# Scores of the last attention stage as four 32-row products over a ring of three bank pairs, with reciprocals on GpSimd

**Profile.** How to read it: one execution, slowest core, us unless ns; L and a number is a source line. 1 busy time by engine, 2 the same in 40 slices (tenths; PEclk the granted TensorE clock), 3 DMA queues, 4 the chain that set the end, 5 groups by cost and what they waited for, 6 DMA issues and landing times.

```text
span 449.3 us, 10266 instructions
## 1 busy us (share of the span) xinstructions
PE 379.7 (85%) x3220; PEld 280.6 (62%) x3220; DVE 328.0 (73%) x1021; ACT 294.5 (66%) x1281; POOL 213.3 (47%) x223
## 2 busy tenths in 40 slices
PE   3459697978998879999436999999999999999972
PEld 1225363647887768888324676666777776666651
DVE  4767887985556887777642677777778777777875
ACT  3058785876235345555111699999999999999881
POOL 7947959620026667777642333333333333333323
PEclk9598796999899999999655799999999999999997
DMA  8905455300000000000000000000000000000001
GB/s 300 374 9 180 144 170 145 108 0 3 1 1 0 2 1 0 1 3 0 0 1 0 2 1 1 2 2 2 1 2 2 2 1 2 3 1 2 8 13 30
DMA packets 10901, 17.14 MB, mean 38 GB/s; under 512 B 736, under 2 KB 8032, under 8 KB 10720
## 3 DMA queue, kind: packets, MB, share of 16 engines
q1 hardware_dynamic: 10848, 16.49, 11.1%
HBM read 15.96 MB, written 0.52 MB: 37 GB/s over the span
## 4 chain that ended last, share of the span: by engine, by line
PE 42%; DVE 3%; issue 2%; POOL 2%; ACT 1%; DVEq 0%; POOLq 0%; ACTq 0%
PE ps L737 11%; PE ps L724 10%; PE ps L799 6%; PE ps L761 3%; PE ps L771 3%; PE ps L763 3%; PE ps L762 3%; PE ps L769 2%; PE ps L781 1%; POOL big_c L425 1%; PE ps L661 0%; DVE nmax L1319 0%; POOL big_b L451 0%; DVE big_a L1344 0%; DVE nmr_l L1305 0%
## 5 line engine op out<-in xcount | busy, mean ns | idle before, releaser
L961 ACT ACTIVATE big_c<-ps,nmax 128x128 f32<-128x128 f32 x384 | 135.1, 395 | 8.8 <-DVE nmax L1319 8.8
L961 ACT ACTIVATION_READ_ACCUMULATOR big_c<-ps,nmax 128x1 f32 x384 | 90.8, 237 | 0.0
L1319 DVE TENSOR_REDUCE nmax<-ps 128x4 f32<-128x512 f32 x96 | 61.8, 686 | 32.5 <-PE ps L737 32.5
L451 POOL TENSOR_TENSOR big_b<-big_a,half 128x512 f32<-128x512 f32 x48 | 49.9, 1040 | 59.4 <-DVE big_a L1344 59.4
L724 PE MATMUL ps<-ident,big_c 128*128 128x128 f32 x384 | 60.3, 280 | 0.0
L849 ACT ACTIVATE big_c<-big_a,nmax 128x128 f32<-128x128 f32 x128 | 49.6, 389 | 15.8 <-DVE nmax L1037 15.4
L737 PE MATMUL ps<-big_b,big_a 64*128 64x512 f32 x192 | 55.7, 658 | 0.0
L724 PEld LDWEIGHTS ps<-ident,big_c 128*128 128x128 f32 x384 | 42.6, 141 | 10.4 <-ACT big_c L961 10.0
L521 PE MATMUL ps<-big_b,nodesT 128*128 128x512 f32 x64 | 37.0, 695 | 14.1 <-DVE big_b L1074 14.0
L444 POOL COPY rrow<-rden 128x128 f32<-128x128 f32 x48 | 13.9, 289 | 69.2 <-DVE rden L1329 69.2
L799 PEld LDWEIGHTS ps<-big_d,v 128*32 128x32 f32 x768 | 18.1, 109 | 36.6 <-issue 36.6
(11 more groups left out here) (176 smaller groups left out, 858.5 us busy)
## 6 DMA issues: line engine op xcount, KB each, us to landing
big_a<-in_fside SPq DMA_DIRECT2D x16, 512.0 KB, 4.3
wd<-in_wd SPq DMA_DIRECT2D x6, 512.0 KB, 5.7
wb<-in_wb SPq DMA_DIRECT2D x1, 2052.0 KB, 15.0
x_all<-in_x SPq DMA_DIRECT2D x1, 512.0 KB, 3.5
ctxT<-in_ctxT SPq DMA_DIRECT2D x1, 512.0 KB, 4.3
rows<-in_rows SPq DMA_DIRECT2D x1, 512.0 KB, 5.5
out<-wb SPq DMA_DIRECT2D x8, 64.0 KB, 1.6
wa<-in_wa SPq DMA_DIRECT2D x1, 320.0 KB, 4.7
```

The lines of the kernel that those rows point to most:

```text
L451: pool.tensor_tensor(km3[:, i % 3, :, :], qk[:, b, 1, :].unsqueeze(1).to_broadcast([E, H3 // 2, T]), half3[:, :].unsqueeze(2).to_broadcast ...
L961: act.activation(p3[:, i % 2, 4 * k + h, :], ps[:, score_bank(i) + k, 128 * h:128 * h + 128], ACT.Exp, bias=nmax3[:, i % 2, 4 * k + h:4 * ...
L1319: dve.tensor_reduce(nmax3[:, i % 2, 4 * k:4 * k + 4], ps[:, score_bank(i) + k, :].rearrange("p (h k) -> p h k", k=T), AX_X, ALU.max, negat ...
```

**Old kernel.**

| what | before |
|---|---|
| time, median of 3 runs | 451.09 us (448.5 to 452.06) |
| the profiled execution: its time, its span | 451.06 us, 449.3 us |
| TensorE busy | 379.7 us (85%) |
| VectorE busy | 328.0 us (73%) |
| ScalarE busy | 294.5 us (66%) |
| GpSimd busy | 213.3 us (47%) |

**Task.**

```python
def _mha(q, k, v, wq, wk, wv, wo):
    B, S, d = q.shape
    dh = d // H
    qh = (q @ wq).reshape(B, S, H, dh)
    kh = (k @ wk).reshape(B, S, H, dh)
    vh = (v @ wv).reshape(B, S, H, dh)
    scores = jnp.einsum('bqhd,bkhd->bhqk', qh, kh) / jnp.sqrt(jnp.asarray(dh, q.dtype))
    attn = jax.nn.softmax(scores, axis=-1)
    ctx = jnp.einsum('bhqk,bkhd->bqhd', attn, vh).reshape(B, S, d)
    return ctx @ wo
nodes = {-1: inputs}
lind = 0
for c in range(NUM_NOD):            # 6 nodes
    nsrc = min(c + 1, MAX_PREV)     # MAX_PREV is 5
    snode = c - nsrc
    eq, ek, ev = (lind + nsrc - 1, lind, lind + nsrc // 2)
    in_q, in_k, in_v = (c - 1, snode, snode + nsrc // 2)
    q = ew[c, 0] * (nodes[in_q] @ We[eq] + be[eq])
    k = ew[c, 1] * (nodes[in_k] @ We[ek] + be[ek])
    v = ew[c, 2] * (nodes[in_v] @ We[ev] + be[ev])
    o = _mha(q, k, v, Wq[c], Wk[c], Wv[c], Wo[c])
    nodes[c] = act_w[c] * o + q
    lind += nsrc
out = nodes[NUM_NOD - 1]
return _layernorm(out, ln_g, ln_b)
```

**Modification.** The keys are masked for two heads instead of four (`pair3`), and the scores of an item are four products over 32 rows of 256 columns each instead of two over 64 rows of 512. Banks 0 to 5 form three pairs. The scores of an item take two pairs, and its turned probabilities go into the second of these. TensorE turns all eight heads at once, issues the output product ahead of the projections, and the scores ahead of the transpose of the reciprocals. The reciprocals are a power of -1 on GpSimd instead of a reciprocal on VectorE. The broadcast reciprocals are copied from PSUM by ScalarE for even items and by VectorE, behind the maxima, for odd ones.

```diff
+        def first_pair(i):
+            return 2 * i % 3
+
+        def second_pair(i):
+            return (2 * i + 1) % 3
+
+        def score_at(i, h):
+
+            pair = first_pair(i) if h < 4 else second_pair(i)
+            return 2 * pair + h // 2 % 2, 128 * (h % 2)
...
+            pool.tensor_tensor(pair3[:, :], half3[:, 0:2], half3[:, 2:4], ALU.add).then_inc(s["half_ready"], 1)
...
             def nodes(at):
                 if (i := at(4)) is not None:
+                    pool.wait_ge(s["d_exp"], 8 * i + 8)
+                    pool.tensor_tensor(rden3[:, i % 2, :], den3[:, i % 2, :], minus_one[:, :],
+                                       ALU.pow).then_inc(s["d_rden"], 1)
                     pool.wait_ge(s["d_rden"], i + 1)
...
-                        pool.wait_ge(s["d_s_ps"], 2 * (i - 2))
+                        pool.wait_ge(s["d_s_ps"], 4 * (i - 2))
                     pool.tensor_tensor(km3[:, i % 3, :, :],
-                                       qk[:, b, 1, :].unsqueeze(1).to_broadcast([E, H3 // 2, T]),
-                                       half3[:, :].unsqueeze(2).to_broadcast([E, H3 // 2, T]),
+                                       qk[:, b, 1, :].unsqueeze(1).to_broadcast([E, 2, T]),
+                                       pair3[:, :].unsqueeze(2).to_broadcast([E, 2, T]),
                                        ALU.mult).then_inc(s["d_km"], 1)
...
             def nodes(at):
                 def turn(i, k):
-                    pe.wait_ge(s["d_exp"], 8 * i + 4 * k + 4)
-                    if i >= 1:
-                        pe.wait_ge(s["d_pT_act" if k else "d_pT_dve"], i)
+                    pe.wait_ge(s["d_exp"], 8 * i + 8)
                     for h in range(4):
-                        last = pe.transpose(ps[:, 4 + k, 128 * h:128 * h + 128], p3[:, i % 2, 4 * k + h, :],
-                                            ident[:, :])
+                        last = pe.transpose(ps[:, 2 * second_pair(i) + k, 128 * h:128 * h + 128],
+                                            p3[:, i % 2, 4 * k + h, :], ident[:, :])
                     last.then_inc(s["d_pT_ps"], 1)
 
-                def scores(i, bank, before):
+                def scores(i):
 
                     c, b = ITEMS[i]
                     pe.wait_ge(s["d_km"], i + 1)
-                    if before >= 0:
-                        pe.wait_ge(s["d_exp"], 8 * before + 8)
-                    if bank:
+                    if i >= 1:
+                        pe.wait_ge(s["d_exp"], 8 * (i - 1) + 4)
+                    if i >= 2:
+                        pe.wait_ge(s["d_pT_dve"], i - 1)
+                        pe.wait_ge(s["d_pT_act"], i - 1)
+                    else:
                         pe.wait_ge(s["n_xnT"], NB)
-                    for k in range(2):
-                        pe.matmul(ps[:, bank + k, :], qk[64 * k:64 * k + 64, b, 0, :],
-                                  km3[64 * k:64 * k + 64, i % 3, :, :],
+                    for j in range(4):
+                        bank, _ = score_at(i, 2 * j)
+                        pe.matmul(ps[:, bank, 0:256], qk[32 * j:32 * j + 32, b, 0, :],
+                                  km3[32 * j:32 * j + 32, i % 3, :, :],
                                   start=True, stop=True).then_inc(s["d_s_ps"], 1)
 
                 back = at(4)
...
                 if back is not None:
                     turn(back, 0)
+                    turn(back, 1)
...
+                if (i := at(5)) is not None:
+                    c, b = ITEMS[i]
+                    (sq, _, _), _ = node_sources(c)
+                    pe.wait_ge(s["f_wres"], 1)
+                    pe.matmul(ps[:, 6, 384:512], wres[:, c, :], nodesT[:, sq, b, :], start=True, stop=False)
+                    pe.wait_ge(s["d_ctxn"], i + 1)
+                    pe.matmul(ps[:, 6, 384:512], wo3[:, c, :], ctxn[:, i % 2, :], start=False,
+                              stop=True).then_inc(s["d_o_ps"], 1)
                 if (i := at(0)) is not None:
...
                     pe.matmul(ps[:, 6, 256:384], nodesT[:, sv, b, :], wf[:, c, 2, :], start=True,
                               stop=True).then_inc(s["d_proj_ps"], 1)
-                if (i := at(5)) is not None:
-                    c, b = ITEMS[i]
-                    (sq, _, _), _ = node_sources(c)
-                    pe.wait_ge(s["f_wres"], 1)
-                    pe.matmul(ps[:, 6, 384:512], wres[:, c, :], nodesT[:, sq, b, :], start=True, stop=False)
-                    pe.wait_ge(s["d_ctxn"], i + 1)
-                    pe.matmul(ps[:, 6, 384:512], wo3[:, c, :], ctxn[:, i % 2, :], start=False,
-                              stop=True).then_inc(s["d_o_ps"], 1)
-                if back is not None:
-                    turn(back, 1)
+                if (i := at(2)) is not None:
+                    scores(i)
 
                 if back is not None:
...
                         pe.wait_ge(s["d_ctxn"], back)
                     pe.transpose(ps[:, 7, 128:256], rrow[:, back % 2, :], ident[:, :]).then_inc(s["d_r_ps"], 1)
...
-                if (i := at(2)) is not None and not (early and step < EARLY):
-                    scores(i, score_bank(i), i - 1 if i < EARLY - 2 else i - 2)
                 if back is not None:
                     b = back % NB
                     pe.wait_ge(s["d_pT_dve"], back + 1)
...
                     for h in range(4):
-                        act.activation(p3[:, i % 2, 4 * k + h, :],
-                                       ps[:, score_bank(i) + k, 128 * h:128 * h + 128], ACT.Exp,
+                        bank, col = score_at(i, 4 * k + h)
+                        act.activation(p3[:, i % 2, 4 * k + h, :], ps[:, bank, col:col + 128], ACT.Exp,
...
-                    act.activation(p3T[:, 4:8, :], ps[:, 5, :], ACT.Copy).then_inc(s["d_pT_act"], 1)
+                    act.activation(p3T[:, 4:8, :], ps[:, 2 * second_pair(i) + 1, :], ACT.Copy).then_inc(s["d_pT_act"], 1)
...
-                if (i := at(4)) is not None:
+                if (i := at(4)) is not None and i % 2 == 0:
                     act.wait_ge(s["d_r_ps"], i + 1)
                     act.activation(r_bc[:, i % 2, :], ps[:, 7, 128:256], ACT.Copy).then_inc(s["d_r"], 1)
...
                 if back is not None:
-                    dve.wait_ge(s["d_exp"], 8 * back + 8)
-                    if back >= 2:
-                        dve.wait_ge(s["d_rrow"], back - 1)
-                    dve.reciprocal(rden3[:, back % 2, :], den3[:, back % 2, :]).then_inc(s["d_rden"], 1)
                     dve.wait_ge(s["d_pT_ps"], 2 * back + 1)
...
-                if (i := at(2)) is not None and not (early and step < EARLY):
-                    maxima(i)
+                if (i := at(2)) is not None:
+                    for k, pair in enumerate((first_pair(i), second_pair(i))):
+                        dve.wait_ge(s["d_s_ps"], 4 * i + 2 * k + 2)
+                        dve.tensor_reduce(nmax3[:, i % 2, 4 * k:4 * k + 4].rearrange("p (j h) -> p j h", h=2),
+                                          ps[:, 2 * pair:2 * pair + 2, 0:256].rearrange("p j (h k) -> p j h k", k=T),
+                                          AX_X, ALU.max, negate=True).then_inc(s["d_max"], 1)
...
+                if back is not None and back % 2:
+                    dve.wait_ge(s["d_r_ps"], back + 1)
+                    dve.tensor_copy(r_bc[:, back % 2, :], ps[:, 7, 128:256]).then_inc(s["d_r"], 1)
                 if back is not None:
                     dve.wait_ge(s["d_pv_ps"], back + 1)
```

More of the change, by code:

```diff
@@ L114, in xattn_ffn_kernel @@
         half3 = sb("half3", [128, H3 // 2])
+        pair3 = sb("pair3", [128, 2])
         minus_half = sb("minus_half", [128, NB])
@@ L117, in xattn_ffn_kernel @@
         half_am = sb("half_am", [T, T])
+        minus_one = half_am[:, 0:H3]
         pad_all = sb("pad_all", [T, NB, T])
@@ L206, in xattn_ffn_kernel @@
         v3 = sb("v3", [T, NB, 2 * VW3])
-        km3 = part(flat_b, 0, 3, H3 // 2, T)
+        km3 = part(flat_b, 0, 3, 2, T)
         nmax3 = sb("nmax3", [T, 2, H3])
@@ L248, in xattn_ffn_kernel @@
         NLAG = 3
-        AFTER = {}
-        EARLY = 0
         def turn_slots(n):
@@ L273, in over_items @@
                 step(lambda k, t=t: t - k if 0 <= t - k < NI else None)
-        def score_bank(i):
-            return 0 if i <= EARLY - 3 else 2 * ((i - EARLY + 3) % 2)
+        def first_pair(i):
[5 more added lines that the diff above has]
+            return 2 * pair + h // 2 % 2, 128 * (h % 2)
         def to_finish(at, k):
@@ L340, in _ @@
                                ALU.add).then_inc(s["half_ready"], 1)
+            pool.wait_ge(s["half_ready"], 1)
+            pool.tensor_tensor(pair3[:, :], half3[:, 0:2], half3[:, 2:4], ALU.add).then_inc(s["half_ready"], 1)
             pool.wait_ge(s["a_veps"], 1)
@@ L462, in _ @@
             each_batch(attn0, 2, {NB: lambda: rstd_b(0)})
-            pool.wait_ge(s["half_ready"], 1)
+            pool.wait_ge(s["half_ready"], 2)
```

(11 more changed lines are left out.)

**Predicted.** Two new orders closing loops over several engines were to bound the last stage: 5.4 us odd, 4.9 us even, mean 5.1, adding about 54 us over some 45 items. Predicted 505 us, 482 to 535.

**Outcome.** Change in run time: +14.2%.

| what | before | after |
|---|---|---|
| median time | 450.46 us (448.5 to 452.06, 4 runs) | 516.1 us (508.93 to 516.87, 4 runs) |
| ratio, with 95% interval | | 1.1417 (1.131 to 1.1524) |
| the profiled execution: its time, its span | 451.06 us, 449.3 us | 508.93 us, 507.2 us |
| first to last projection of the last stage | 240.8 to 420.0 us, 179.2 us | 233.2 to 466.6 us, 233.4 us |
| behind the last projection | 29.3 us | 40.6 us |

The account below looks back on a forecast made before the run.

Parts of the forecast that it names:

- What set the pace before: Last stage: TensorE sets the pace, busy for a whole 30 us stretch, 3.89 us from one item's score products to the next.
- What the narrower products save: Scores on TensorE: four 32-row products take about 0.6 us instead of 1.06; TensorE then needs about 3.4 us an item, gain not kept.
- The odd items: Last stage, odd items: value products wait for VectorE's copy behind both maxima, next turns behind value products; 5.4 us.
- The even items: Last stage, even items: ScalarE's second four exponentials stand behind its copy, which waits for a transpose after the scores; 4.9 us.
- The sum: Last stage: mean 5.1 us an item, 1.2 us more than before; over some 45 items about 54 us.
- The clock: TensorE: its pauses may also lower its granted clock, which would cost more; no size given.
- The reciprocals on GpSimd: Last stage: reciprocals on GpSimd, idle two thirds of the time, lie off the two loops; no size given.
- The other side: Last stage: waits overlap, TensorE still sets the pace at 3.4 us an item, about 430 us; faster by over 1%: chance 0.05.

**Why the prediction was right.**

The main cause of the slowdown is the order in which the engines take the copies of the broadcast reciprocals, not the shape of the score products and not the engine that makes the reciprocals. For odd items VectorE's copy stands behind two maxima; for even items the transpose that ScalarE's copy waits for stands behind the scores. With both orders undone and all else of the change kept, the kernel took 464.92 us, 1.037 times the kernel before, where the change as made stood at 1.142 times.

- **What set the pace before.** The forecast took TensorE as the only limit of the last stage, 3.89 us an item. The trace of before bears that out (30.00 us busy in 30), and so does the loss: it came when TensorE was made to wait, 22.3 us busy in 30.
- **What the narrower products save.** The forecast put four products of 32 rows at 0.6 us in place of 1.06. They take 0.64. The size was right. That the gain is lost altogether, as the forecast had it, was not tried by itself: no run put the wide products back. On odd items TensorE waits longer than the 0.42 us saved; on even items the scores stand in the loop, so their length should count there.
- **The odd items.** The forecast put them at 5.4 us: value products wait for a copy behind both maxima, and the next turns stand behind the value products. Its terms add up to 5.67, not 5.4 (2.2 + 1.04 + 1.38 + 0.28 + 0.57 + 0.2). Measured 5.24 us, since each operation of VectorE starts before the record of the one ahead of it ends: the three writes took 0.79 us up to the start of the maxima instead of 1.04, and the maxima 1.20 up to the start of the copy instead of 1.38. So the path was right, two terms were too long, and a slip in the addition took most of that back: that 5.4 came so near is luck. The forecast wait is there, 1.55 us ahead of the value products. With the copy alone moved ahead of the maxima the odd period fell to 4.17 us and the kernel to 481.74 us, 1.078 times the kernel before.
- **The even items.** The forecast put them at 4.9 us: ScalarE's last four exponentials wait for a copy that waits for a transpose behind the scores. Measured 4.88 us; here every term held: 2.14 us to the scores, 0.65 to the transpose, 0.53 to the first of the four exponentials and 1.56 to the next turns. With that transpose ahead of the scores as well, the even period fell from 4.87 to 4.09 us and the kernel from 481.74 to 464.92 us.
- **The sum.** Forecast 5.1 us an item and 54 us in all; the trace shows 5.06 us an item and 54.2 us more between first and last projection. The agreement to a fraction of a microsecond is luck: with the odd terms added up as listed it would have been 5.3 us an item, about 63 us and 514 us in all. What the sum lacked is the end: it stopped at the last projection, and the drain behind it grew from 29.3 to 40.6 us. There the last transposes wait up to 2.7 us for the same copy on VectorE, and the granted clock was 0.70 in the last 27 us, against 0.89 in the last 29 us of before; with the copy ahead of the maxima the drain took 33.0 us. In the profiled execution of 508.93 us the earlier start of the stage hides 7.6 us of that. The other executions, at about 516 us, have no trace; the kernel with the reciprocals back on VectorE has one, of 516.31 us, and there the stage began at 241.3 us, with the same length and the same drain to within 0.5 us. So the 11 us between 505 and 516 are, as far as the traces show, the drain.
- **The clock.** The forecast said that pauses may lower it, with no price. In the profiled execution it was 1.00 from 270 to 450 us but for one stretch of 30 us at 0.94, so it is a small part there; in the drain it was lower than before. It became a large part when only the transpose was moved ahead of the scores: that kernel took 516.77 us, since every second even item then ran its turns at the lower clock.
- **The reciprocals on GpSimd.** The forecast called them off the loops. That held: back on VectorE, the kernel took 515.54 us, 1.150 times before, with an interval of 1.144 to 1.157 that overlaps the 1.131 to 1.152 of the change. But it gave no price, and the price was high: 1.64 us an item against 0.19. The row for it stood in the trace of before, a power on the same shape, 128x8, that took 1.66 us.
- **The other side.** Had the waits overlapped, TensorE would have gone on setting the pace at 3.4 us an item, about 430 us in all. No run came near: even with both orders undone an item takes 4.07 us, 0.19 us more than before. TensorE is busy 26.50 us in 30 there, 3.6 us an item, and waits for the other 0.5. What keeps it there was not isolated; the candidates are all eight turns at once, which wait 0.55 us for exponentials at the end of the even period, and the copy on VectorE, for which the value products still wait 0.43 us on odd items.

**What to carry to other kernels.**

In a pipeline where each engine takes its instructions in order, price a new order by walking one item's loop across the engines, from an event to the same event of the next item, for each parity by itself; the shares of busy time say nothing on it. A small copy put behind two long operations of its new engine costs most of their length as soon as the limiting engine waits for it (here 1.07 of 1.28 us). Where two such loops alternate, undo both before judging either: one that is left can take back the gain of the other, here by way of the clock.

**What the runs showed of the hardware that was not expected.**

In the kernel with only the transpose moved ahead of the scores, TensorE paused for 1.69 us on every second item, and every second such pause was followed by turns at the lower clock (granted clock 0.50, 1.97 us instead of 1.09). The pauses of 1.55 us in the changed kernel were followed by it once between 290 and 400 us, in some eleven such pauses. With both orders undone no pause in that stretch was longer than 0.55 us, and no turns ran slow. What else tells the cases apart the traces do not show, so no limit can be read from them.

GpSimd's power took 1.64 us on 128x8 elements, 1.03 us on 128x4 and, in the final normalization, 0.58 us on 128x1: its time grows with the elements of a partition. On 128x8 it takes 8 times as long as VectorE's reciprocal of the same shape (0.20 us).
